# Four buffers in the source-ordered stage and the first gate, one scan over both partition halves in the second gate

## The edit

In `first_gate` the gather targets and index tiles go from two buffers to four, and each engine's order is told by offsets from a common step:

```diff
-        ends = [ph.sb(f"ends{s}", [P, G, P + 2]) for s in (0, 1)]
-        src_i = [ph.sb(f"src_i{s}", [P, G], I32) for s in (0, 1)]
+        ends = [ph.sb(f"ends{s}", [P, G, P + 2]) for s in range(4)]
+        src_i = [ph.sb(f"src_i{s}", [P, G], I32) for s in range(4)]
...
             # GpSimd, rows_of
-                    pool.wait_ge(turned, n - 1)
-                    pool.wait_ge(located, n - 1)
+                    pool.wait_ge(turned, t.n - 3)
+                    pool.wait_ge(located, t.n - 3)
...
             # ScalarE
-                    copy(*ahead(n, i, s, 2))
-                    open_gate(*ahead(n, i, s, 2))
-                    locate(*ahead(n, i, s, 3))
-                    index(*ahead(n, i, s, 5))
+                index(t.ahead(6))
+                locate(t.ahead(2))
+                copy(t.ahead(2))
+                open_gate(t.ahead(2))
```

In `second_gate` the same tiles and the turned rows get four buffers, and the two scans become one; what the scan reads and writes is copied in and out by ScalarE:

```diff
+        ends = [ph.sb(f"ends{s}", [P, G, P]) for s in range(4)]
+        src_i = [ph.sb(f"src_i{s}", [P, G], I32) for s in range(4)]
+        ends_t = [ph.sb(f"ends_t{s}", [P, BLOCK]) for s in range(4)]
...
             # VectorE: near rows of block t + 2 and gated rows of block t in one scan
-                nc.vector.tensor_tensor_scan(ends_t[s][0:D, :], same[s][0:D, :], turn_b[s][0:D, :], before, ...
-                nc.vector.tensor_tensor_scan(ends_t[s][D:P, :], same[s][D:P, :], pay[s][D:P, :], before, ...
-                nc.vector.tensor_copy(carry[s][D:P, :], ends_t[s][D:P, BLOCK - 1:BLOCK]).then_inc(carried, 1)
+                nc.vector.tensor_tensor_scan(run[s][part, :], same[s][part, :], given[s][part, :], before, ALU.mult, ALU.add
+                                             ).then_inc(scanned, 1)
...
+            def step(t):
+                weigh(t)
+                scan(t)
+                reduce(t.ahead(-2))
+                add(t.ahead(-1))
+                scale(t.ahead(-2))
+                centre_rows(t.ahead(-1))
...
             # ScalarE
-                nc.scalar.activation(ends_t[s][D:P, :], turn_b[s][D:P, :], ACT.Copy).then_inc(copied, 1)
+                nc.scalar.activation(given[t.slot(2)][NEAR, :], turn_b[t.slot(2)][NEAR, :], ACT.Copy).then_inc(near_given, 1)
+                nc.scalar.activation(ends_t[t.s][FAR, :], turn_b[t.slot(2)][FAR, :], ACT.Copy).then_inc(far_copied, 1)
+                nc.scalar.activation(ends_t[t.s][NEAR, :], run[t.slot(2)][NEAR, :], ACT.Copy).then_inc(near_kept, 1)
+                nc.scalar.activation(ends_t[t.s][FAR, :], run[t.slot(2)][FAR, :], ACT.Copy).then_inc(sums_kept, 1)
...
+            def step(t):
+                index(t.ahead(7))
+                give(t.ahead(AHEAD))
+                take_root(t.ahead(-2))
+                keep_near(t.ahead(AHEAD))
+                keep_sums(t)
+                open_gate(t.ahead(1))
+                squares(t.ahead(-1))
...
             # TensorE
+                mix(t.ahead(-1))
+                produce(t.ahead(1))
+                turn(t.ahead(3))
```

In `source_sums` the scatter's indices and rows, and its semaphore, go from two to four:

```diff
+        put_i = [ph.sb(f"put_i{s}", [P, G], I32) for s in range(4)]
-        out = [ph.sb(f"out{s}", [P, G, D]) for s in (0, 1)]
+        out = [ph.sb(f"out{s}", [P, G, D]) for s in range(4)]
...
             # VectorE, place and finish
-                if not t.fresh(2):
-                    dve.wait_ge(scattered[s], 64 * t.use(2))
+                if not t.fresh(4):
+                    dve.wait_ge(scattered[s], 64 * t.i)
```

More of the change, by code:

```diff
@@ L1899, in load_near_same, with load_far_same @@
+            def load_near_same(t):
+                if not t.inside(BLOCKS):
+                    return
+                s = t.slot(2)
+                if not t.fresh(2):
+                    sp.wait_ge(spread, t.n - 1)
                     hold(sp, ph.passed)
-                sp.dma_start(same[s][0:D, :], st["same_next"][bass.ds(back(n), 1)].broadcast_to([D, BLOCK])
+                sp.dma_start(same[s][0:D, :], st["same_next"][bass.ds(back(t.n), 1)].broadcast_to([D, BLOCK])
                              ).then_inc(near_same[s], 16)
-            def load_far_same(n, i, s):
-                if not fresh(n):
-                    sp.wait_ge(summed, n - 1)
+            def load_far_same(t):
+                if not t.inside(BLOCKS):
+                    return
+                s = t.slot(2)
+                if not t.fresh(2):
+                    sp.wait_ge(summed, t.n - 1)
@@ L1921, in _, with store @@
[L1921 to L1926, removed]
+            def store(t):
+                if not t.inside(BLOCKS):
+                    return
+                s = t.slot(2)
+                sp.wait_ge(finished, t.n + 1)
+                hold(sp, ph.passed)
+                sp.dma_start(run_rows(st["h1_tab"], back(t.n)), flat(out[s][:])).then_inc(stored[s], 16)
@@ L1931, in _, with rows_of @@
         def _(pool):
-            def rows_of(n, s):
-                pool.wait_ge(indexed, n + 1)
-                if not fresh(n):
-                    pool.wait_ge(turned, n - 1)
-                    pool.wait_ge(located, n - 1)
[L1937 to L1946, removed]
+            def rows_of(t):
+                if not t.inside(BLOCKS):
+                    return
+                pool.wait_ge(indexed, t.n + 1)
+                if not t.fresh(4):
+                    pool.wait_ge(turned, t.n - 3)
+                    pool.wait_ge(located, t.n - 3)
+                gather_rows(nc, [(ends[t.s][:, q, D:P + 2], q) for q in range(G)], st["x1_tab"], src_i[t.s],
+                            gathered[t.s], ph.passed)
+            def step(t):
+                rows_of(t.ahead(5))
+            over_ring(pool, BLOCKS, step, 4, 5, 6)
         @block.vector
@@ L1950, in _, with spread_near @@
             steps = Steps(dve, chain, 1)
[L1952 to L1960, removed]
+            def spread_near(t):
+                if not t.inside(BLOCKS):
+                    return
+                s = t.slot(2)
+                dve.wait_ge(turned, t.n + 1)
+                dve.wait_ge(near_same[s], 16 * (t.use(2) + 1))
+                if not t.fresh(1):
+                    dve.wait_ge(spread, t.n)
+                if not t.fresh(2):
+                    dve.wait_ge(mixed, t.n - 1)
+                before = 0.0 if t.fresh(1) else ends_t[1 - s][0:D, 0:1]
@@ L1968, in weigh, with add_up @@
                 nc.vector.tensor_tensor(pay[s][D:P, :], gate[s][D:P, :], gate_b[s][D:P, :], ALU.mult
                                         ).then_inc(paid, 1)
[L1971 to L1977, removed]
+            def add_up(t):
+                if not t.inside(BLOCKS):
+                    return
+                s = t.slot(2)
+                dve.wait_ge(paid, t.n + 1)
+                dve.wait_ge(far_same[s], 16 * (t.use(2) + 1))
+                if not t.fresh(1):
+                    dve.wait_ge(carried, t.n)
+                before = 0.0 if t.fresh(1) else carry[1 - s][D:P, :]
@@ L2014, in _, with index @@
             act.preload_act_table_set("sigmoid_and_others")
[L2016 to L2019, removed]
+            def index(t):
+                if not t.inside(BLOCKS):
+                    return
+                if not t.fresh(4):
+                    act.wait_ge(gathered[t.s], 64 * t.i)
+                nc.scalar.activation(src_i[t.s][:], st["src_g"][:, bass.ds(back(t.n) * G, G)], ACT.Copy
@@ L2059, in _, with copy @@
-            locate(2, 1, 0)
-            index(4, 2, 0)
-            over_pairs(act, BLOCKS, step, tail=6)
+                cols = bass.ds(back(t.n) * G, G)
+                nc.scalar.activation(st["src_head"][:, cols], ends[t.s][:, :, P], ACT.Copy)
+                nc.scalar.activation(st["src_tail"][:, cols], ends[t.s][:, :, P + 1], ACT.Copy).then_inc(located, 1)
+            def copy(t):
+                if not t.inside(BLOCKS):
+                    return
+                s = t.slot(2)
+                act.wait_ge(turned, t.n + 1)
+                if not t.fresh(2):
+                    act.wait_ge(mixed, t.n - 1)
+                    act.wait_ge(carried, t.n - 1)
+                nc.scalar.activation(ends_t[s][D:P, :], turn_b[s][D:P, :], ACT.Copy).then_inc(copied, 1)
@@ L2063, in _, with turn @@
+            over_ring(act, BLOCKS, step, 4, 6, 6)
         @block.tensor
         def _(pe):
[L2065 to L2070, removed]
+            def turn(t):
+                if not t.inside(BLOCKS):
+                    return
+                s = t.slot(2)
+                pe.wait_ge(gathered[t.s], 64 * (t.i + 1))
+                pe.wait_ge(near_in[t.s], 16 * (t.i + 1))
+                if not t.fresh(2):
+                    pe.wait_ge(copied, t.n - 1)
+                    pe.wait_ge(spread, t.n - 1)
@@ L2119, in second_gate @@
+        gate = [ph.sb(f"gate{s}", [P, BLOCK]) for s in (0, 1)]
         v, out, square, res = ([ph.sb(f"{n}{s}", [P, G, D]) for s in (0, 1)] for n in ("v", "out", "square", "res"))
-        src_i = [ph.sb(f"src_i{s}", [P, G], I32) for s in (0, 1)]
```

(177 more changed lines are left out.)

411 lines of the change are left out of this document (164 added, 247 removed).

## The computation

```python
def _res_gated_conv(x, Wk, Wq, Wv, Ws, b, src, dst, num_nodes):
    k = x @ Wk
    q = x @ Wq
    v = x @ Wv
    msg = jax.nn.sigmoid(k[dst] + q[src]) * v[src]
    agg = jax.ops.segment_sum(msg, dst, num_segments=num_nodes)
    return agg + x @ Ws + b
h = _res_gated_conv(x, Wk1, Wq1, Wv1, Ws1, b1, src, dst, n)
h = jax.nn.relu(h @ Wl1 + bl1)
h = _res_gated_conv(h, Wk2, Wq2, Wv2, Ws2, b2, src, dst, n)
h = jax.nn.relu(h @ Wl2 + bl2)
```

## The kernel as it stood

| | us |
|---|---|
| time, median of 3 runs | 8247.72 (8242.58 to 8255.86) |
| profiled execution, its own time | 8248.95 |
| its span | 8246.3 |
| VectorE busy | 5414.0 (66%) |
| GpSimd busy | 5164.6 (63%) |
| TensorE busy | 4162.5 (50%) |
| ScalarE busy | 3836.2 (47%) |
| first gather issued in first gate, in second gate, in source sums | 2895.6, 3540.7, 5049.7 |
| last gather issued in each | 3520.8, 4253.9, 6395.0 |

### One profiled run, no edit

One profiled execution on the slowest core, in us unless ns is written; L12 is line 12 of the kernel. 1 busy time (PEld: TensorE's weight loads), 2 busy tenths in 40 slices (PEclk: granted clock), 3 DMA queues, 4 the chain that ended last, 5 costly groups with the idle time before them and its releaser, 6 DMA issues. The chain is left out here.

```text
span 8246.3 us, 107745 instructions
## 1 busy us (share of the span) xinstructions
PE 4162.5 (50%) x17071; PEld 2938.0 (36%) x17071; DVE 5414.0 (66%) x10345; ACT 3836.2 (47%) x9961; POOL 5164.6 (63%) x5069
## 2 busy tenths in 40 slices
PE   1000767771455556666665664555555577722222
PEld 1000555551333334434444443232232455522222
DVE  5112888887699856678878886666666666633333
ACT  0001666661699922256656665666665444411110
POOL 0674777775776166655557775666666555577777
PEclk9999887885677756655557776666666778755555
DMA  1122444441344344444445553111111355522222
GB/s 42 21 24 43 142 144 147 147 149 48 110 128 133 100 97 104 101 102 107 107 105 139 137 137 87 46 48 46 47 47 46 109 176 171 170 67 61 59 57 54
DMA packets 939840, 784.59 MB, mean 95 GB/s; under 512 B 537276, under 2 KB 684973, under 8 KB 939415
## 3 DMA queue, kind: packets, MB, share of 16 engines
q1 hardware_dynamic: 782968, 603.04, 24.8%
q0 software_dynamic: 156800, 180.84, 10.6%
HBM read 499.87 MB, written 294.03 MB: 96 GB/s over the span
## 5 line engine op out<-in xcount | busy, mean ns | idle before, releaser
L1007 POOL DMA_INDIRECT ab_two<-att_rows,ab_pair_i x392 | 464.6, 1185 | 405.3 <-issue 222.5
L1007 POOL DMA_INDIRECT sa_ends<-x_tab,sa_src_i x392 | 396.9, 1012 | 351.6 <-ACT sa_src_i L3521 254.5
L1007 POOL DMA_INDIRECT gb_ends<-h_tab,gb_src_i x392 | 414.7, 1058 | 318.5 <-ACT gb_src_i L999 212.1
L1007 POOL DMA_INDIRECT ga_ends<-x_tab,ga_src_i x392 | 421.7, 1076 | 224.8 <-ACT ga_src_i L2019 120.7
L1007 POOL DMA_INDIRECT ka_two<-pairs,ka_pair_i x392 | 370.0, 944 | 285.4 <-ACT ka_pair_i L748 171.6
L1618 POOL DMA_INDIRECT x_tab<-mb_run,mb_put_i x392 | 400.5, 1022 | 210.5 <-issue 95.3
L1007 POOL DMA_INDIRECT aa_ends<-x_tab,aa_src_i x392 | 394.0, 1005 | 168.2 <-issue 100.2
L3003 POOL DMA_INDIRECT x_tab<-ab_out,ab_put_i x392 | 406.4, 1037 | 140.1 <-issue 139.8
L1007 POOL DMA_INDIRECT ma_ends<-in_x,ma_dst_i x392 | 411.9, 1051 | 119.5 <-issue 111.0
L3867 PE MATMUL bank<-ident,sb_pay 128*65 128x128 f32 x392 | 109.5, 435 | 740.5 <-DVE sb_pay L3754 740.5
L1007 POOL DMA_INDIRECT ma_ends<-in_x,ma_src_i x392 | 392.3, 1001 | 134.8 <-issue 127.2
(11 more groups left out here) (608 smaller groups left out, 16638.4 us busy)
## 6 DMA issues: line engine op xcount, KB each, us to landing
att_rows<-aa_term SPq DMA_DIRECT2D x98, 268.0 KB
x_tab<-ma_wide SPq DMA_DIRECT2D x98, 264.0 KB
ma_xn<-in_x SPq DMA_DIRECT2D x98, 256.0 KB
h_tab<-ma_h_out SPq DMA_DIRECT2D x98, 256.0 KB
x_tab<-ma_z_out SPq DMA_DIRECT2D x98, 256.0 KB
mb_l_x<-x_tab SPq DMA_DIRECT2D x98, 256.0 KB, 2.9
mb_l_res<-x_tab SPq DMA_DIRECT2D x98, 256.0 KB
x_tab<-mb_l_out SPq DMA_DIRECT2D x98, 256.0 KB, 2.1
```

Source lines behind the costliest of these rows:

```text
L1007: nc.gpsimd.indirect_dma_start(dst, None, table, bass.IndirectOffsetOnAxis(ap=index[:, q:q + 1], axis=0)).then_inc(sem, 16)
```

## On the chip

Faster: a run takes 3.8% less time than it did.

| | before | after |
|---|---|---|
| time, median of 4 runs, us | 8247.06 | 7937.16 |
| ratio (95% interval) | | 0.9621 (0.9605 to 0.9638) |
| profiled execution, its own time | 8248.95 | 7933.81 |
| its span | 8246.3 | 7932.1 |
| VectorE, ScalarE busy | 5414.0, 3836.2 | 5267.6, 3959.3 |

The change saves 310 us. Cut by the start of the first gather (`L1007`) of each stage, the two profiled executions differ as follows. The names of the stages that the diff does not touch: edge terms (`aa_`), first sage (`sa_`), second sage (`sb_`).

What follows compares the result with a forecast made beforehand. Each of three stages was taken as bound by a different loop; gains of 180 (source sums), 95 (first gate) and 60 (second gate) sum to 335 us, giving 7912 us. Predicted 7915 us, range 7845 to 8030.

Steps and rivals of the forecast that it cites:

- the forecast sum: Gains of source sums, first gate and second gate: 180 + 95 + 60 = 335 us, giving 7912 us.
- not all of the wait comes back in source sums: Source sums: four buffers remove VectorE's 329.5 us scatter wait, 3.4 per block, but gain only 1.8 x 98, about 180 us.
- a loop of ScalarE and VectorE closes at 12.0 us per block: Source sums: ScalarE's chain from centred rows to inverse, 6.1 us, plus VectorE's from shared sums to centred rows, 6.0.
- The 13.8 us per block of before: Source sums before the change: 1355 us for 98 blocks, the starting length from which the gain was priced.
- four buffers bring the first gate near GpSimd's 5.5 us per block: First gate: 6.5 us per block falls near the four gathers' 5.5, as GpSimd loses 120.7 us waiting for indices; about 95 us.
- in the second gate ScalarE becomes the limit at 6.7 us: Second gate, 7.4 us per block: a scan and small copy leave VectorE, three copies join ScalarE; about 60 us gained.
- The way to end slower: Second gate's loop closes at 8 us per block, source sums' loop stays as long, first gate gains nothing: 8310 us; slower 0.03.

## Review

### Why the prediction was right, and where it missed

The kernel got 310 us faster where 335 were forecast, and it did so in the three changed stages. Together they gave 334 us, as good as the forecast sum, but that is luck in part: source sums gave 14 more than forecast, the first gate 9 less and the second gate 6 less. The main cause is one wait in source sums. VectorE wrote the indices of a scatter into one of two tiles, and so waited in every block until the scatter of two blocks before had landed: 329.5 us in 91 waits. GpSimd's scatter came after four gathers in its queue, and its landing released VectorE, then ScalarE's kept rows, then GpSimd's next gathers, so that the stage ran as one closed chain of 14 us per block. The kernel before shows one turn of it, from 5738.60 to 5752.56:

```profile
5738.60 0.16 DVE L3132 TENSOR_TENSOR ab_put_i<-ab_res,near_off 128x4 int32<-128x4 f32 x1 [3.54 <-DMA x_tab<-ab_out,ab_put_i]
5738.88 0.42 ACT L3193 ACTIVATE ab_res<-ab_two 128x260 f32<-128x260 f32 x1 [0.15 <-DVE ab_put_i L3132]
...
5740.26 1.25 POOL L1007 DMA_INDIRECT ab_two<-att_rows,ab_pair_i  x1 [3.06 <-ACT ab_res L3193]
...
5746.08 1.02 POOL L3003 DMA_INDIRECT x_tab<-ab_out,ab_put_i  x1 [0.30 <-issue]
...
5750.14 0.98 POOL L3003 DMA_INDIRECT x_tab<-ab_out,ab_put_i  x1 [0.30 <-issue]
...
5752.56 0.16 DVE L3132 TENSOR_TENSOR ab_put_i<-ab_res,near_off 128x4 int32<-128x4 f32 x1 [3.58 <-DMA x_tab<-ab_out,ab_put_i]
```

With four index tiles the stage went from 1421.0 to 1227.1 us. With source sums alone put back it took 1421.3 again, with the wait at 329.7; with that part alone in the old kernel the time was 0.9767 of it. With four index tiles but only two result tiles the stage took 1226.5. Point by point:

- **The forecast that not all of the wait comes back in source sums, since a loop of ScalarE and VectorE closes at 12.0 us per block: right in size, and half right in its reason.** The stage gave 194 us for 180 forecast; a block took 11.9 us in the median and 12.0 in the mean of the inner blocks. The 13.8 us per block of before was a window of 1355 us divided by all 98 blocks, which it did not hold: from gather to gather a block took 14.0, and with that the same sum gives 196. The loop named was not the one on top either. With four index tiles for the gather too, which takes away ScalarE's wait for the gather's landing, the blocks took 11.7 us and the stage 36 us less, 22 of them in the blocks and 14 in its start. The named loop closes at 11.7; the forecast missed a second one of 11.9 through the gather's landing, ScalarE's index, logarithm and kept rows. Its sum of two stretches read off the timeline, 6.1 and 6.0, was about 0.4 too long, which hid the difference.
- **The forecast that four buffers bring the first gate near GpSimd's 5.5 us per block, 95 us: right, a little large.** The stage gave 86 us in the profiled pair, and putting it back, buffers and order together, cost 78 us of time by the ratios. It now runs at 5.7 us per block with GpSimd at 1.07 us per gather and 0.3 between: the four gathers need 5.5, and the rest is the stage's start and end.
- **The forecast that in the second gate ScalarE becomes the limit at 6.7 us, 60 us: right in size and limit, wrong in what it gave the credit to.** The stage gave 54 us; in 610 us ScalarE handled 91 blocks, 6.7 us each, busy for 6.4. The forecast took the gain from the scan that leaves VectorE and did not mention the four gather targets, though TensorE had waited 221 us for the gathers to land. With both scans kept and only the gather's tiles made four, the stage took 698.3 us: 42 us of the 54. There VectorE was busy 599 of 670 us with no wait above 23; the single scan, with its copies and the new order, moved the limit to ScalarE for 12 us more.
- **The sum had no term for first sage, the largest miss of it.** The stage is not in the diff and took 776.3 us in place of 754.9. Its instructions are the same, but TensorE's granted clock there was 0.78 in place of 0.81 (the mean of steps at 1.2 and 2.4 GHz). It is 775 to 778 us in all six profiles that have four gather targets in the second gate, also with source sums or the first gate put back; it was 762.4 with source sums alone changed, where the granted clock was 0.79, so that the time does not follow the clock in step. Why is open: the length goes along with the second gate's four gather targets, with edge terms and source sums in between, in one profile of each kernel, and no run changed the clock by itself.
- **The way to end slower did not come.** It had the second gate's loop through root, copies, table load, sigmoid, product and scan at 8 us. The load for the root stands ahead of ScalarE's wait for the variance in most blocks (ScalarE waited for the variance before it 33.5 us in 21 of 89 blocks), and the loop stayed within ScalarE's own 6.7: what VectorE's scan waited for in all 91 blocks was ScalarE's next copy (`gb_given`), 51.9 us.

A figure of the Trainium skill would have changed this last point. By the Trainium skill, page ScalarE: Activation LUTs, section "What ACT_TABLE_LOAD costs", a switch of tables takes 1283 ns and a drain of about 1380 more, 2.66 us; two in each block would put ScalarE at an estimated 9.2 us per block. The trace has the 1283 ns and no such drain, and it decides here: in the second gate a copy ends at 3800.64, the load runs from 3800.66 to 3801.94 and the root starts at 3801.95.

```profile
3800.05 0.59 ACT L2333 ACTIVATE gb_ends_t<-bank 64x512 f32<-64x512 f32 x1
...
3800.66 1.28 ACT L2374 ACT_TABLE_LOAD   x1
...
3801.95 0.30 ACT L2374 ACTIVATE gb_root<-gb_var,eps 128x4 f32<-128x4 f32 x1
```

### What to carry to other kernels

Where an engine waits in every block for a DMA of two blocks before, look at the smallest tile that the wait protects: here four index tiles of four columns gave the whole 194 us, and four result tiles added nothing. When such a wait goes, list every loop of the stage with its length before pricing the gain, since here three of them (11.7, 11.9 and GpSimd's 11.1 us) lay within 1 us. A change with two parts in one stage wants each part priced alone: in the second gate the part with the most new code was worth 12 of 54 us.

### What the runs showed of the hardware

- A scan of 512 elements along the partition takes the same on 64 and on 128 partitions: 1.27 to 1.28 us for 64 by 512 (the two scans of the kernel before, one of them in the first row) and 1.28 for 128 by 512 (`gb_run`), while a product of 64 by 512 takes 0.69. By the Trainium skill, page DVE: opcode table, instruction layouts, handler registers and perf-mode slots, paragraph "Feedback", the built-in scan runs at half throughput; the trace comes near that, 1.28 to 0.69.

```profile
L2207 DVE TENSOR_TENSOR_SCAN gb_ends_t<-gb_same,gb_ends_t,bank 64x512 f32<-64x512 f32 x97 | 123.4, 1272 | 30.2 <-PE bank L2341 28.7
```

```profile
3800.06 1.28 DVE L2250 TENSOR_TENSOR_SCAN gb_run<-gb_same,gb_run,gb_given 128x512 f32<-128x512 f32 x1 [0.33 <-ACT gb_given L2330]
...
3805.35 0.69 DVE L2229 TENSOR_TENSOR gb_given<-gb_gate,bank 64x512 f32<-64x512 f32 x1 [0.76 <-ACT gb_gate L2357]
```

- In source sums after the change, every eleventh block takes 13.0 to 13.2 us. In these blocks GpSimd stood still for 1.69 us between the first and the second gather, where 0.30 is usual, with nothing in the profile to wait for. It does so seven times in the stage, each 88 of its DMAs (11 blocks) after the last, and at the same seven DMAs in the kernel with source sums alone changed and in the one with four index tiles for the gather. In this last kernel the inner blocks take 11.6 to 12.0 us from result to result, so the standstill was absorbed; what makes it is open.

```profile
5506.10 0.97 POOL L1007 DMA_INDIRECT ab_two<-att_rows,ab_pair_i  x1 [1.69 <-issue]
5507.37 0.95 POOL L1007 DMA_INDIRECT ab_two<-att_rows,ab_pair_i  x1 [0.30 <-issue]
```

- A stage that no edit touched changed by 21 us, and its granted clock changed with it. The windows of first sage, before and then after: TensorE is busy 541.8 us for 2901 matmuls and then 557.1 for 2888. The two do not go in step: with source sums alone changed the clock was 0.79 and TensorE busy 557.3 us in a window of 738, as long as after the whole change, and the stage took 762.4 us, not 776.3.

```profile
6480.00:7210.00 730.00, 541.76 (x2901) 406.69 (x2899) 499.32 (x771) 307.47 (x769) 389.66 (x385) 0.81 0.56 173
```

```profile
6145.00:6893.00 748.00, 557.14 (x2888) 419.38 (x2887) 496.96 (x769) 304.65 (x768) 392.61 (x384) 0.78 0.55 169
```
